# Attention stage of a small language-model layer: one root operation for three norms, type rows on VectorE, scores in one stretch, all lists reordered

**Trace summary.** How to read it: one execution, slowest core, us unless ns; L and a number is a source line. 1 busy time by engine, 2 the same in 40 slices (tenths; PEclk the granted TensorE clock), 3 DMA queues, 4 the chain that set the end, 5 groups by cost and what they waited for, 6 DMA issues and landing times.

```text
span 354.6 us, 9981 instructions
## 1 busy us (share of the span) xinstructions
PE 285.0 (80%) x3518; PEld 262.8 (74%) x3518; DVE 218.1 (62%) x613; ACT 193.7 (55%) x584; POOL 232.6 (66%) x303
## 2 busy tenths in 40 slices
PE   0019998999989999998520799997999899999960
PEld 0018787988878888886310699996999799999950
DVE  4667889487858787654366577779766333443410
ACT  1415887678768787777120344455577354555410
POOL 6379999999999998523701625667566566666340
PEclk9999999899989999999955599999999999999995
DMA  6806013313121303031170313232563213441000
GB/s 104 322 13 236 12 36 113 99 35 106 39 94 41 106 28 94 27 97 53 63 272 1 105 25 57 51 53 40 135 151 65 42 38 54 61 62 25 2 0 0
DMA packets 16128, 26.21 MB, mean 74 GB/s; under 512 B 4400, under 2 KB 12304, under 8 KB 16080
## 3 DMA queue, kind: packets, MB, share of 16 engines
q1 hardware_dynamic: 8784, 17.29, 14.9%
q0 software_dynamic: 7296, 8.28, 12.6%
HBM read 19.65 MB, written 7.01 MB: 75 GB/s over the span
## 4 chain that ended last, share of the span: by engine, by line
PE 51%; POOL 27%; DVE 8%; issue 5%; DMA 4%; ACT 2%; SPq 1%; POOLq 0%; DVEq 0%; ACTq 0%
PE bank L973 19%; PE bank L1179 18%; POOL xn L390 10%; POOL rstd L384 4%; POOL h L358 4%; DMA stage<-in_wqkvp 3%; POOL h L377 2%; PE bank L998 2%; PE bank L967 2%; POOL vare L382 2%; POOL base L365 2%; PE bank L1015 2%; POOL base L368 2%; PE bank L1048 2%; PE bank L968 2%
## 5 line engine op out<-in xcount | busy, mean ns | idle before, releaser
L466 POOL DMA_INDIRECT out<-y,idx_out x34 | 55.9, 1645 | 51.5 <-DVE y L927 49.9
L1179 PE MATMUL bank<-e,stage 128*128 x408 | 73.8, 331 | 0.8 <-DVE yb L923 0.8
L595 ACT ACTIVATE stage<-bank,b_sb 128x128 f32<-128x128 f32 x204 | 56.8, 367 | 25.9 <-PE bank L973 25.9
L1179 PEld LDWEIGHTS bank<-e,stage 128*128 128x128 f32 x408 | 65.5, 191 | 1.0 <-issue 1.0
L973 PE MATMUL bank<-xg_hi,w 128*128 128x128 f16 x612 | 62.2, 222 | 0.0
L973 PE MATMUL bank<-xg_lo,w 128*128 128x128 f16 x408 | 60.2, 222 | 0.0
L517 ACT ACTIVATE probs<-bank,negmax 128x128 f32<-128x128 f32 x192 | 55.3, 389 | 0.2 <-DVE negmax L674 0.2
L390 POOL TENSOR_SCALAR xn<-h,mv,rstd 128x192 f32<-128x192 f32 x64 | 52.8, 830 | 2.4 <-POOL rstd L384 1.8
L973 PEld LDWEIGHTS bank<-xg_hi,w 128*128 128x128 f16 x612 | 53.0, 99 | 0.4
L454 POOL DMA_INDIRECT xg<-xrows,idx_in x34 | 35.8, 1054 | 26.6 <-DVE idx_in L865 16.5
L923 DVE TENSOR_TENSOR yb<-bank,b_sb 128x192 f32<-128x192 f32 x34 | 12.2, 358 | 52.9 <-PE bank L1179 48.2
(11 more groups left out here) (200 smaller groups left out, 666.0 us busy)
## 6 DMA issues: line engine op xcount, KB each, us to landing
w_f<-in_wexp SPq DMA_DIRECT2D x8, 768.0 KB, 6.9
e<-in_wexp SPq DMA_DIRECT2D x8, 576.0 KB, 4.2
xrows<-xn SPq DMA_DIRECT2D x16, 128.0 KB, 1.7
out<-h SPq DMA_DIRECT2D x16, 96.0 KB, 1.7
stage<-in_wqkvp SPq DMA_DIRECT2D x2, 576.0 KB, 8.3
b_sb<-in_b SPq DMA_DIRECT2D x1, 768.0 KB, 4.5
xg<-xrows,idx_in POOLq DMA_INDIRECT x34, 2.9
out<-y,idx_out POOLq DMA_INDIRECT x34, 3.5
```

What stands on the lines that cost most here:

```text
L466: pool.indirect_dma_start(out=out, out_offset=bass.IndirectOffsetOnAxis(ap=idx_out[:, o:o + 1], axis=0), in_=y[:, o % YB, :], in_offset=No ...
L595: ins = act_e.activation(act[:, par, f * P:(f + 1) * P], bank[:, 2 * par + half, (f % 3) * P:(f % 3 + 1) * P], ACT.Gelu, bias=b1_sb[:, ds( ...
L1179: ins = pe.matmul(to, act[:, 1 - par, c * P:(c + 1) * P], wide(e_2[:, ds(found[o], 1), c * D:(c + 1) * D]), start=(c == 0), stop=(c == FC ...
```

**Timings so far.**

| what | value |
|---|---|
| time, median of 3 | 357.62 us (356.26 to 357.71) |
| profiled execution | 356.36 us, span 354.6 us |
| granted TensorE clock, mean | 0.94 |
| busy share TensorE, VectorE, ScalarE, GpSimd | 80%, 62%, 55%, 66% |
| chain of waits, share of the span on TensorE, GpSimd | 51%, 27% |
| chain runs along GpSimd's list, nearly alone | 19.17 to 118.9 us |
| chain runs along TensorE's list | 118.94 to 161 us |
| first write of norm 2 on the chain | about 58 us |
| last root and write of norm 2 | 173.86 and 174.63 us |

**Task.**

```python
e = word_emb[ids] + pos_emb + type_emb[types]
h = layer_norm(e) * gamma + beta                       # norm 0
x = layer_norm(h)                                      # norm 1
q, k, v = heads(x @ w_qkv.T)
h = h + softmax(q @ k.T * 0.25) @ v @ w_proj.T + b_proj
x2 = layer_norm(h)                                     # norm 2
# two sets of four experts (192 -> 768 -> 192, exact gelu); a token goes to the argmax of
# softmax(x2 @ Ws + bs) in each; the first set has every token, the second only the tokens
# that are over the first set's capacity of 512 (by rank of their probability)
out = h + common(x2) + dropped * unique(x2)
```

**Change tried.**

- The root operations of the three norms (add epsilon, power -0.5) of one step are done as one pair of operations on three columns. For that the mean and variance of the three norms lie side by side, and the pair of step i takes norm 0 of sequence i + 4, norm 1 of i + 3 and norm 2 of i - 2.
- The base rows (type times difference plus position) are no longer made on GpSimd. GpSimd adds the position rows to the gathered word rows, VectorE adds the type row in one operation.
- Norm 2 is written once, 192 columns wide, into a tile whose remaining 64 columns hold zeros. Before, columns 128 to 192 were written twice. The transfer to DRAM is split in two, and the routing weights' lower half is padded with zeros instead of repeated.
- The scores of a sequence are computed in one stretch over four row groups, with one semaphore each; before, they were in two stretches over two row groups each, with transposes between.
- The bias preparation moves from the start to step -1. The lists of all four engines are put in another order, and the loop runs from -9 to NT + 9 instead of from -6 to NT + 6.

```diff
-        for i in range(-6, NT + 6):
+        for i in range(-9, NT + 9):
...
 GpSimd
-            def rstd_of(m, n):
-                pool.wait_ge(s_mv[m], n + 1)
-                pool.tensor_scalar(vare[:, m, :], mv[:, m, n % 2, 1:2], EPS, None, ALU.add).then_inc(s_ve[m], 1)
-                pool.wait_ge(s_ve[m], n + 1)
-                pool.tensor_tensor(rstd[:, m, n % 2, :], vare[:, m, :], minus_half[:, :], ALU.pow).then_inc(s_rs[m], 1)
+            def roots(n):
+                upto(pool, s_mv[0], clip(n + 1, NT))
+                upto(pool, s_mv[1], clip(n, NT))
+                upto(pool, s_mv[2], n - LAG + 1)
+                pool.tensor_scalar(vare[:, :], mv[:, n % 2, :, 1], EPS, None, ALU.add).then_inc(s_ve, 1)
+                upto(pool, s_h, clip(n - 1, NT))
+                pool.wait_ge(s_ve, n + 1)
+                pool.tensor_tensor(rstd[:, n % 2, :], vare[:, :], minus_half[:, :], ALU.pow).then_inc(s_rs, 1)
...
-                pool.tensor_tensor(h[:, n, :], h[:, n, :], base[:, n % BB, :], ALU.add).then_inc(s_e, 1)
+                pool.tensor_tensor(h[:, n, :], h[:, n, :], pos_sb[:, :], ALU.add).then_inc(s_add, 1)
...
+            def second_norm(n):
+                pool.wait_ge(s_rs, n + LAG + 1)
+                upto(pool, s_X2, n - 1)
+                upto(pool, s_x, 32 * (n - 1))
+                at = (n + LAG) % 2
+                pool.tensor_scalar(xn2[:, n % 2, 0:D], h2[:, n % 2, :], mv[:, at, 2, 0:1], rstd[:, at, 2:3],
+                                   ALU.subtract, ALU.mult).then_inc(s_xn2, 1)
             def body(i):
+                roots(i + 4)
+                first_norm(i + 3)
+                word_rows(i + 7)
+                second_norm(i - 2)
+                embedding(i + 6)
...
 VectorE
+            def type_rows(n):
+                if within(n, NT):
+                    dve.wait_ge(s_add, n + 1)
+                    stt(out=h[:, n, :], in0=ty[:, 1, :], scalar=types_f[:, n:n + 1], in1=h[:, n, :], op0=ALU.mult,
+                        op1=ALU.add).then_inc(s_e, 1)
...
+            def body(i):
+                bn_aggr(2, i - 3, (i - 3 + LAG) % 2, s_xn2, i - 3 - 1)
+                maxima(i, 3)
+                logits_out(i - 5)
+                maxima(i, 2)
+                values_out(i)
+                keys_out(i + 1)
+                normalised(i - 1)
+                type_rows(i + 4)
+                scaled(i + 3)
+                halves_lo(i)
+                embedded(i + 3)
+                stats_of_e(i + 4)
+                stats_of_h(i + 3)
+                residual(i - 2)
+                bn_aggr(1, i + 3, (i + 3 + 1) % 2, s_xn, 2 * (i + 3 - 1))
+                stats_of_h2(i - 2)
+                bn_aggr(0, i + 4, (i + 4) % 2, s_rs, i + 4 - 1)
+                maxima(i + 1, 0)
+                rows_lo(i + 2)
+                maxima(i + 1, 1)
...
 TensorE
-                    pair = (2 * half, 2 * half + 1)
+                    for r in range(RG):
...
+            def body(i):
+                turn(i - 1, 3)
+                turn(i - 1, 2)
+                values_of(i)
+                embedded_t(i + 1, True)
+                attended_t(i - 2, False)
+                scores(i)
+                second_t(i - 4)
+                weighted(i - 1)
+                keys_of(i + 1)
+                turn(i, 0)
+                turned_back(i - 1)
+                queries_of(i + 1)
+                turn(i, 1)
...
 ScalarE
+            def body(i):
+                exps(i - 1, 0)
+                attended(i - 2)
+                exps(i - 1, 1)
+                exps(i - 1, 3)
+                exps(i - 1, 2)
+                queries(i)
+                turned(i - 1, 1)
+                turned(i - 1, 0)
+                turned(i - 1, 2)
+                turned(i - 1, 3)
+                halves_hi(i)
+                rows_hi(i + 1)
+                second_rows(i - 4)
```

More of the change, by code:

```diff
@@ L39 @@
 CAP = N // E
-BB = 4
-EARLY = 4
+LAG = 6
 TC = NT + E - 1
@@ L128, in build @@
         stats = sb("stats", [P, 3, 6], F32)
-        mv = sb("mv", [P, 3, 2, 2], F32)
-        vare = sb("vare", [P, 3, 1], F32)
-        rstd = sb("rstd", [P, 3, 2, 1], F32)
+        mv = sb("mv", [P, 2, 3, 2], F32)
+        vare = sb("vare", [P, 3], F32)
+        rstd = sb("rstd", [P, 2, 3], F32)
         xn = sb("xn", [P, 2, DX], F32)
@@ L236, in build @@
         s_mv = [sem(f"s_mv{n}") for n in range(3)]
-        s_ve = [sem(f"s_ve{n}") for n in range(3)]
-        s_rs = [sem(f"s_rs{n}") for n in range(3)]
+        s_ve, s_rs = sem("s_ve"), sem("s_rs")
         s_hg, s_h, s_bias, s_xn = sem("s_hg"), sem("s_h"), sem("s_bias"), sem("s_xn")
@@ L243, in build @@
         s_v, s_h2 = sem("s_v"), sem("s_h2")
-        s_S = [sem(f"s_S{half}") for half in range(2)]
+        s_S = [sem(f"s_S{r}") for r in range(RG)]
         s_max = [sem(f"s_max{r}") for r in range(RG)]
@@ L329, in body @@
                 if within(n, NT):
[L330 to L332 removed]
+                    sp.wait_ge(s_xn2, n + 1)
+                    upto(sp, s_x, 32 * n)
+                    sp.dma_start(xrows[ds(n * P, P), 0:D], xn2[:, n % 2, 0:D]).then_inc(s_x, 16)
+                    sp.dma_start(xrows[ds(n * P, P), D:DX], xn2[:, n % 2, P:D]).then_inc(s_x, 16)
             each_step(body)
@@ new lines, in first_norm @@
+            def first_norm(n):
+                pool.wait_ge(s_rs, n + 2)
+                upto(pool, s_T, n - 1)
+                at = (n + 1) % 2
+                for lo, to in ((0, 0), (P, D)):
+                    pool.tensor_scalar(xn[:, n % 2, to:to + D - lo], h[:, n, lo:], mv[:, at, 1, 0:1], rstd[:, at, 1:2],
+                                       ALU.subtract, ALU.mult).then_inc(s_xn, 1)
+            def second_norm(n):
[5 more added lines that the diff above has]
+                                   ALU.subtract, ALU.mult).then_inc(s_xn2, 1)
@@ L396, in _ @@
             word_rows(2)
[L397 to L401, removed]
             pool.wait_ge(s_pt, 2)
-            pool.wait_ge(s_types, 1)
+            pool.wait_ge(s_zero, 3)
             def body(i):
[L406 to L432, removed]
+                if within(i + 4, NT + LAG):
+                    roots(i + 4)
+                if within(i + 3, NT):
+                    first_norm(i + 3)
+                if 3 <= i + 7 < NT:
+                    word_rows(i + 7)
+                if within(i - 2, NT):
+                    second_norm(i - 2)
+                if within(i + 6, NT):
+                    embedding(i + 6)
             each_step(body)
@@ L628, in _ @@
-            dve.wait_ge(s_bias, 8)
-            stt(out=bias_rows[:, :], in0=bias_f[:, 1, :], scalar=ident[:, 2:3], in1=bias_m[:, 1, :], op0=ALU.mult,
-                op1=ALU.add).then_inc(s_bias, 1)
+            dve.memset(mv[:, :, :, :].rearrange("p a m c -> p (a m c)"), 1.0).then_inc(s_zero, 1)
+            for n in range(2):
+                dve.memset(xn2[:, n, D:DX], 0.0).then_inc(s_zero, 1)
+            dve.wait_ge(s_emb, 16 * 3)
+            dve.tensor_tensor(pos_sb[:, :], pos_sb[:, :], ty[:, 0, :], ALU.add).then_inc(s_pt, 1)
@@ L631, in _ @@
+            dve.tensor_tensor(ty[:, 1, :], ty[:, 1, :], ty[:, 0, :], ALU.subtract).then_inc(s_pt, 1)
+            dve.tensor_copy(types_f[:, :], types_sb[:, :]).then_inc(s_types, 1)
             dve.wait_ge(s_pt, 2)
             dve.wait_ge(s_types, 1)
[L633 to L636, removed]
+            dve.wait_ge(s_zero, 3)
@@ new lines, in projection_bias @@
+            def projection_bias():
+                dve.wait_ge(s_bproj, 16)
+                dve.memset(row_xs[:, :], XS).then_inc(s_bias, 1)
+                dve.tensor_scalar(bias_f[:, 0, :], bproj_sb[:, :], VS / UN / XS, None, ALU.mult).then_inc(s_bias, 1)
+                dve.wait_ge(s_bias, 2)
+                dve.tensor_copy(bias_h[:, 0, :], bias_f[:, 0, :]).then_inc(s_bias, 1)
+                dve.wait_ge(s_bias, 3)
+                dve.tensor_tensor(bias_f[:, 1, :], bias_f[:, 0, :], bias_h[:, 0, :], ALU.subtract).then_inc(s_bias, 1)
+                dve.tensor_scalar(bias_m[:, 0, :], bias_h[:, 0, :], ident[:, 0:1], None, ALU.mult).then_inc(s_bias, 1)
+                dve.wait_ge(s_bias, 5)
+                dve.tensor_copy(bias_h[:, 1, :], bias_f[:, 1, :]).then_inc(s_bias, 1)
+                dve.wait_ge(s_bias, 6)
+                stt(out=bias_m[:, 1, :], in0=bias_h[:, 1, :], scalar=ident[:, 1:2], in1=bias_m[:, 0, :], op0=ALU.mult,
+                    op1=ALU.add).then_inc(s_bias, 1)
+                dve.tensor_tensor(bias_f[:, 1, :], bias_f[:, 1, :], bias_h[:, 1, :], ALU.subtract).then_inc(s_bias, 1)
+                dve.wait_ge(s_bias, 8)
+                stt(out=bias_rows[:, :], in0=bias_f[:, 1, :], scalar=ident[:, 2:3], in1=bias_m[:, 1, :], op0=ALU.mult,
+                    op1=ALU.add).then_inc(s_bias, 1)
@@ L650, in bn_stats, with bn_aggr @@
             def bn_stats(m, source, ready, n):
[L652 to L659, removed]
+                if within(n, NT):
+                    dve.wait_ge(ready, n + 1)
```

(150 more changed lines are left out.)

108 lines of the change are left out of this document (27 added, 81 removed).

**Outcome.** Run time went down by 3.8%.

The kernel after takes 343.78 us (342.36 to 343.94, 4 runs) against 357.66 us before (4 runs): ratio 0.9621, 95% interval 0.9588 to 0.9655, so 13.9 us less. The profiled execution has a span of 342.0 us; before it was 354.6 us.

The account below looks back on a forecast made before the run. GpSimd, then TensorE, was taken to bound the attention stage. Gains of 9, 2 and 0.8 us against 1.5 us lost were written as 357.6 - 10.6, about 347 us, 8 times in 10 between 340 and 354 us.

Parts of the forecast that it names:

- What bounds the kernel: Attention stage: GpSimd sets the step from about 55 to 119 us, TensorE from 119 to 161 us.
- GpSimd's turn: Attention stage, middle: one turn of GpSimd's list takes 9.11 us; seven steps from about 9.3 to 8.0 us, 9 us.
- What is taken off that turn: GpSimd's list: type rows 1.71 us, root operations about 2.0, half the second norm 0.8; 4.5 us of 9.11.
- TensorE's turn: Attention stage, 119 to 161 us: scores stretch saves 0.2 to 0.6 us; five steps from 8.39 to 8.0, 2 us.
- The floor of 7.7 us a step: Attention steps: VectorE comes to 7.65 us, ScalarE 7.7, so no engine can get much under 7.7.
- The lead-in and collisions: Attention stage: deeper lead-in and collisions of nearly full queues stand against the gains, say 1.5 us.
- The second norm at the end: End of the attention stage: the last second norm comes 0.8 us earlier.
- The stages after 181 us stay as they are: Everything after 181 us, the experts included: no change in time.
- The way to slower: Attention steps: joint root waits for the latest of three statistics; twelve steps at 9.5 us, about 361 us; slower 0.07.
- The sum: Whole kernel: 9 us, 2 us and 0.8 us gained, 1.5 us against; written as 357.6 - 10.6, about 347 us.

**Why the prediction was right, and where it missed.**

**The main cause.** GpSimd set the step between about 55 and 119 us, and the change takes enough off its turn that its list no longer does. With that part alone (type rows on VectorE, second norm written once, in the kernel before, old order, roots and scores as they were) the time fell from 357.4 to 346.0 us, 11.4 of the 13.9 us of the whole change. With GpSimd's old work put back into the changed kernel it took 372.3 us, and its steps were 9.1 us again instead of 7.7. That kernel also runs root pairs for sequences that don't exist, so its steps are the cleaner measure, not its time. The one scores stretch alone, in the kernel before, gave 0.8 us, which its interval doesn't separate from nothing.

TensorE's clock is not what made these steps long. In the kernel before the granted clock fell twice in this part:

```profile
64.00:68.00 4.00, 4.00 (x41) 3.93 (x39) 2.24 (x7) 3.30 (x12) 3.83 (x8) 0.68 0.34 127
...
102.00:106.00 4.00, 4.00 (x44) 3.98 (x41) 2.27 (x7) 3.64 (x13) 3.83 (x8) 0.73 0.33 122
```

The scores came late there (two steps of 11.5 us by their starts), but GpSimd is busy 3.83 of 4 us in both windows, its turns around them are 9.1 us, and the chain of waits stays on its list.

**What bounds the kernel** was read rightly: GpSimd in the middle, TensorE behind it. With only GpSimd's turn made lighter, TensorE is busy 20.00 of 20 us from 70 to 90 us, where it had been busy 18.98.

**GpSimd's turn** was taken as 9.3 us, from one turn of 9.11. Its mean over seven steps was 9.54 by the starts of the scores (9.48 by six turns of its own list, 55.26 to 112.14 us). A turn in which VectorE splits expert weights is 0.7 us longer, and the one turn that was copied had none. This term was too small by 1.7 us over seven steps.

**What is taken off that turn** was put at 4.5 us. The windows of seven steps each (sequence 4 to 11), kernel before and kernel after, show GpSimd busy 62.74 and 41.10 us, so 9.0 and 5.9 us a step, 3.1 less:

```profile
58.25:125.01 66.76, 62.27 (x800) 54.66 (x799) 47.77 (x146) 49.16 (x144) 62.74 (x101) 0.95 0.25 79
```
```profile
60.78:115.22 54.44, 52.52 (x799) 45.89 (x798) 48.10 (x151) 47.50 (x144) 41.10 (x51) 1.00 0.35 103
```

The joint pair of root operations takes 1.13 us and not the 0.8 us of one pair, and the write that went is the one of 64 columns, 0.59 us and not half of the two, 0.8. That cost little: GpSimd's list as a whole is now far shorter than TensorE's turn, and its operations count only in a loop with other engines, 0.15 us a step (below).

**TensorE's turn** was forecast to lose 0.2 to 0.6 us by the scores stretch, to about 8.0. This was the right mechanism and the term most under-sized. The turn lost 0.86 (8.39 to 7.53 us from 115 to 145 us): 24 products take 0.95 us where two stretches took 0.94 each, and 0.17 us came from the routing product on all 128 rows, which the prediction did not name; about 0.3 us are lost again in a wait for VectorE. Most of the time gained by the stretch was given back. With the lighter GpSimd in place the stretch shortened eleven steps by 3.7 us, but it made the lead-in 2.7 us longer, and the kernel went from 346.0 to 344.7 us, a difference within the noise of the two (ratios 0.965 to 0.9776 and 0.9594 to 0.9691).

**The floor of 7.7 us a step**, from VectorE and ScalarE being full, met the number (7.67 us on average over eleven steps) by luck. In the windows above neither is full: VectorE is busy 48.10 and ScalarE 47.50 us in seven steps, 6.9 and 6.8 us a step, and from 115 to 145 us the steps took 7.53, under the floor. Between 56 and 115 us a loop through VectorE, ScalarE, GpSimd and TensorE set them, 15.37 us for two, 0.15 us a step above TensorE's own 7.53.

**The lead-in and collisions** were put at 1.5 us. The lead-in alone cost 2.5 us. One placement makes up all of it: the bias preparation stands between two maxima that ScalarE waits for. With it moved one step earlier the scores of sequence 4 start at 57.87 us, where the change has 60.78 and the kernel before 58.25, and the kernel took 341.8 us, 2.0 less.

**The second norm at the end** was forecast 0.8 us earlier; the part from the last scores to the first gather is 0.9 us shorter, but hardly by this term. The last write takes 1.03 us instead of 1.59, while the joint root and its addition ahead of it take 1.11 instead of 0.78: 0.2 us net. Where the rest comes from stays open.

**"The stages after 181 us stay as they are"** failed. The experts took 163.1 us after and 161.3 before. Measured from the first gather, the first tile's products with the experts' second weights start after 11.93 us in the kernel after and 11.57 before, so 0.36 of the 1.75 us are lost by there. Another 1.12 us are lost in one place, just behind the product that sorts the tokens of the second expert set (at 234.52 us after, 248.50 before): the next 30 products take 2.81 us after and 1.68 before, and the granted clock is the difference. The stretch in the kernel after, then the same in the kernel before:

```profile
234.00:236.00 2.00, 1.48 (x27) 1.49 (x28) 1.89 (x6) 0.00 (x0) 0.58 (x2) 0.50 0.12 39
236.00:238.00 2.00, 2.00 (x24) 2.00 (x23) 1.90 (x8) 0.88 (x3) 1.69 (x2) 0.65 0.14 35
```
```profile
248.00:250.00 2.00, 1.50 (x36) 1.51 (x37) 1.89 (x6) 0.00 (x0) 0.58 (x2) 1.00 0.21 51
250.00:252.00 2.00, 2.00 (x23) 2.00 (x21) 1.88 (x8) 1.66 (x6) 1.70 (x2) 1.00 0.13 29
```

In both kernels TensorE had stood idle for 2 us (0.00 busy from 232 to 234 us, and from 246 to 248), and in the kernel before the clock held all the same; why it fell in the other stays open. The remaining 0.3 us are lost behind it.

The clock also shows at the start of the experts. Windows of the kernel after, then of the kernel before with the lighter GpSimd:

```profile
184.00:186.00 2.00, 2.00 (x21) 1.94 (x19) 1.28 (x3) 0.39 (x1) 1.39 (x3) 0.50 0.28 82
...
188.00:190.00 2.00, 2.00 (x32) 2.00 (x30) 1.21 (x3) 0.76 (x3) 0.14 (x1) 0.60 0.27 82
190.00:192.00 2.00, 2.00 (x24) 2.00 (x22) 1.61 (x4) 1.72 (x6) 0.00 (x0) 1.00 0.00 0
```
```profile
184.00:186.00 2.00, 0.69 (x2) 0.29 (x2) 0.90 (x2) 0.25 (x1) 1.69 (x2) 0.50 0.33 102
...
188.00:190.00 2.00, 2.00 (x25) 2.00 (x23) 1.97 (x4) 0.78 (x3) 1.70 (x2) 0.59 0.45 131
190.00:192.00 2.00, 1.85 (x40) 1.61 (x38) 1.00 (x3) 1.25 (x5) 1.07 (x2) 1.00 0.21 66
```

TensorE was nearly idle in the routing ahead of this (0.69 of 10 us from 170 to 180 us in the kernel after) and stands at 0.50, which is 1.2 GHz. Both kernels get 1.0 (2.4 GHz) only shortly before 190 us, though the experts' first gather started 4.6 us earlier in the changed one (178.93 against 183.54). Part of the time won was spent on products at half speed: from the gather to the products with the second weights are 11.93 us in the changed kernel and 9.38 in the lighter one, whose experts took 160.7 us in all.

**The way to slower**, one root operation that waits for the latest of three statistics, so that each wait goes round through GpSimd and back, came in kind but not in size. Between 56 and 115 us the chain does run from VectorE's statistic through the joint root, the norms and the transposes to the next scores, but the round closes in 7.69 us a step, 0.15 above TensorE's turn, and not in 9.5. The 28.0 us in 100 that GpSimd waits ahead of its roots are for the most part idle time that costs nothing. The joint roots and the new order of the lists were not taken apart from each other. Together they stand between 344.7 us (both other parts in the old order) and 343.8 us, and the 2.0 us that the bias placement costs are in that. So an estimate is that the two are worth up to about 3 us; no run shows it, and the difference of 0.9 us is itself within the noise.

**The sum.** The terms as written (9, 2 and 0.8 us less 1.5) make 10.3 us and not 10.6. By the profiled executions the steps gave 15.9 us where 11 were forecast, the end 0.9 where 0.8, the lead-in took 2.5 where 1.5, and the experts took 1.75 where nothing: 12.6 us in all (13.9 between the medians of the times). So the time of 343.8 us came out under the forecast 347 because two terms were too small (GpSimd's turn, TensorE's turn), and nearer to it than these would have left it because two were too favourable (the lead-in, the experts).

**What to carry to other kernels.**

Where one engine's queue sets the step in part of a stage, take work off that queue first: what another engine saves there is not seen (0.8 us, within the noise, for the scores stretch alone, 11.4 us for the lighter GpSimd alone). Average a turn over several turns before it goes into a sum, as one turn in two here was 0.7 us longer. After a step gets shorter, look for what moved into the lead-in (2.9 us here for one placement): setup work belongs in a stretch in which its engine idles.

**What the runs showed of the hardware.**

Two engines met at SBUF. In the timeline of the kernel before:

```profile
55.05 0.95 DVE L666 SCALAR_TENSOR_TENSOR e_w<-w_f,masked 128x768 f16<-128x768 f32 x1
55.26 1.19 POOL L377 TENSOR_TENSOR h<-h,base 128x192 f32<-128x192 f32 x1
```

The same GpSimd addition took 0.59 us in turns in which VectorE did not run this operation, and 1.19, 1.13 and 1.18 us at 55.26, 74.26 and 112.14 us, where it began 0.2 to 0.3 us behind it; at 91.47 us a one-column operation that takes 0.22 us took 0.93 beside it. The three additions each ended 0.45 us after VectorE's operation. That explains the turns of 9.8 us among those of 9.1. The Trainium skill, page "SBUF — State Buffer", section "SBUF: two separate sides", says that VectorE, when it has two inputs in SBUF, and GpSimd take a shared pair of ports as an exclusive lock for the whole instruction, and the other blocks. The trace agrees in the main: VectorE's operation has two SBUF inputs, and the GpSimd operation is longer by most of what was left of it (0.60 of 0.74 us at 55.26).

Row groups of TensorE side by side: 24 f32 products of 32 rows took 0.95 us with four row groups in turn and 1.27 us in pairs. The Trainium skill, page "TensorE: Matmul & The Clock Gate", section "The mechanism", says that a weight load overlaps running matmuls only where the row group differs. The two runs agree with that in direction; they don't show which of the loads or the products set the 0.95 us.

A GpSimd power on three columns took 0.89 us and on one column 0.61 on average (0.57 undisturbed), so one pair for three norms (0.89 and 0.24 us) costs less than half of three pairs (0.61 and 0.24 us each).
